# The last attention with two heads on the two partition halves

## The edit

Two heads now lie on partitions 0 to 63 and 64 to 127. Each score is four products of 64 rows for each of two heads (high by high, high by low, low by high, unit rows by shift), written to the two banks of a pair; a block is one such product for each head. Masks are products too, also those of the blocks, in four small pieces. Queries are worked in two halves of 512: four slots for the first, eight for the second. One ring of three bank pairs serves scores, blocks, latents, shifts and outputs, and each eviction takes both banks at once. The shift is prepared and loaded for each half of the queries on its own. Values are read in place, with no copy for each group, and their products come after each slot of a half instead of after whole key tiles.

```diff
+        SLOTS = [(0, j, P * j, 512 - P * j) for j in range(4)] + [(1, j, max(512, P * j), min(512, SEQ - P * j)) for j in range(TB)]
+        BLOCKS = [(3, 0), (2, 0), (1, 0), (0, 0), (4, 0), (5, 0), (6, 0), (7, 0), (7, 1), (6, 1), (5, 1), (4, 1)]
+        def small_uses(q, x):
+            return ([("shift", q, 1)] if x == 0 and q > 0 else []) + \
+                   ([("latent", q + 1, 1)] if x == 2 and q + 1 < NG else []) + \
+                   ([("output", q - 1)] if x == 3 and q > 0 else []) + \
+                   ([("shift", q + 1, 0)] if x == 5 and q + 1 < NG else []) + \
+                   ([("latent", q + 2, 0)] if x == 10 and q + 2 < NG else [])
...
+        def banks_of(use):
+            first = 2 * (PLACE[use] % 3)
+            return first, PS[:, first:first + 2, :]
...
+            def wait_for_banks(use):
+                u = PLACE[use]
+                if u >= 3:
+                    before = ORDER[u - 3]
+                    pe.wait_ge(exp1_done if before[0] == "score" else aux_free, COUNT[before])
...
             def block(q, x, m):
...
-                fill(u, lambda: pe.matmul(PS[:, bank, 0:width], lt_hl[:, k, h, i * P:(i + 1) * P],
-                                          lat_hi[:, bass.ds(b * SEQ + c * 512, width)], start=True, stop=True))
+                for half, rows in enumerate(halves):
+                    mm = pe.matmul(PS[:, first + half, 0:width], lt_hi[rows, q % 2, i // 4, m, (i % 4) * P:(i % 4 + 1) * P],
+                                   lat_hi[rows, b * SEQ + c * 512:b * SEQ + c * 512 + width], start=True, stop=not own)
+                if own:
+                    for x2 in range(2):
+                        for half, rows in enumerate(halves):
+                            skip = 64 if half != x2 else 0
+                            mm = pe.matmul(PS[:, first + half, width - P + skip:width], ident16[x2][rows, :],
+                                           query_mask[x2][rows, skip:], start=False, stop=(x2 == 1))
...
+            def scores(q, x, m):
...
-                pe.matmul(where, lat_hi[:, keys], lt_hl[:, k, h, queries], start=True, stop=False)
-                mm = pe.matmul(where, lat_lo[0:RANK + 2, keys], lt_hm[0:RANK + 2, k, h, queries],
-                               start=False, stop=(lo > 0))
-                if lo == 0:
-                    mm = pe.matmul(where[:, 0:P], ident16[:], late16[:], start=False, stop=True)
+                for n, (left, right) in enumerate(((lat_hi, lt_hi), (lat_hi, lt_lo), (lat_lo, lt_hi), (shift_unit, shift_rows))):
+                    for half, rows in enumerate(halves):
+                        mm = pe.matmul(PS[:, first + half, 0:width], left[rows, keys] if n < 3 else left[rows, :],
+                                       right[rows, q % 2, c, m, queries], start=(n == 0), stop=(n == 3 and not own))
+                if own:
+                    for x2 in range(2):
+                        for half, rows in enumerate(halves):
+                            cols = P if half != x2 else 64
+                            mm = pe.matmul(PS[:, first + half, 0:cols], ident16[x2][rows, :], key_mask[x2][rows, 0:cols],
+                                           start=False, stop=(x2 == 1))
...
+                for x in range(NS):
+                    scores(q, x, 0)
+                    if q + 1 < NG:
+                        block(q + 1, x, 0)
+                    if x > 0:
+                        values(q, x - 1)
+                    elif q > 1:
+                        values(q - 1, NS - 1)
+                    scores(q, x, 1)
+                    if q + 1 < NG:
+                        block(q + 1, x, 1)
+                    for use in small_uses(q, x):
+                        small(use)
...
             def exps(q, x, m):
+                act.activation(prob1[:, x % 2, 2 * m:2 * m + 2, 0:width], banks[:, :, 0:width],
                                ACT.Exp, scale=RANK ** -0.5).then_inc(exp1_done, 1)
...
+            def latent_rest(q, half):
+                dve.tensor_tensor(lt_lo[:, q % 2, half, :, :], banks, lt_hi[:, q % 2, half, :, :], ALU.subtract).then_inc(aux_free, 1)
...
             def block(q, x, m):
-                    ins = dve.tensor_tensor_reduce(spare[:, 0:width], PS[:, bank, 0:width], late[:, 512 - width:512],
-                                                   1.0, -3e38, ALU.add, ALU.max, accum)
+                dve.tensor_reduce(maxima1[:, q % 2, :, m, column], banks[:, :, 0:width], AX.X, ALU.max).then_inc(aux_free, 1)
...
+            def prepare_shift(q, half):
+                dve.wait_ge(aux_free, COUNT["block", q, 3 if half == 0 else NS - 1, 1])
+                if half == 1:
+                    dve.tensor_tensor(m[:, :, 4:8], m[:, :, 4:8], m[:, :, 8:12], ALU.max).then_inc(max_ready, 1)
+                dve.tensor_scalar(shift[:, k, half, :, 0, :, :], top, -1.0 / SHIFT, None, ALU.mult).then_inc(max_ready, 1)
+                dve.scalar_tensor_tensor(out=shift[:, k, half, :, 1, :, :], in0=shift[:, k, half, :, 0, :, :], scalar=-SHIFT,
+                                         in1=top, op0=ALU.mult, op1=ALU.subtract).then_inc(max_ready, 1)
```

More of the change, by code:

```diff
@@ L201, in two_layers @@
                  for rt, _ in routing]
-        prob1 = [carve(HG * w).rearrange("p (h t) -> p h t", h=HG) for w in (SEQ, SEQ - P)]
-        after = at[0]
-        at[0] -= HG * (SEQ - P)
+        prob1 = carve(2 * HG * 512).rearrange("p (k h t) -> p k h t", k=2, h=HG)
         experts.append(experts_buffers(1, len(CH1)))
[L207 to L211, removed]
         oT = carve(SEQ)
@@ L1025, in two_layers @@
[L1025 to L1115, removed]
+        (x_att1, aux_full, aux_free, lt_hi_done, score_done, exp1_done, pv1_done, oT_ready, max_ready, y_done, y_ready,
+         y_t, yT_ready, o_done, chain1, hm_ready, const1, passed_pe) = (
+            S(n) for n in ("x_att1 aux_full aux_free lt_hi_done score_done exp1_done pv1_done oT_ready max_ready y_done "
+                           "y_ready y_t yT_ready o_done chain1 hm_ready const1 passed_pe").split())
@@ new lines, in two_layers @@
+        shift_loaded = [S("shift_loaded0"), S("shift_loaded1")]
+        SLOTS = [(0, j, P * j, 512 - P * j) for j in range(4)] + [(1, j, max(512, P * j), min(512, SEQ - P * j)) for j in range(TB)]
+        NS = len(SLOTS)
+        BLOCKS = [(3, 0), (2, 0), (1, 0), (0, 0), (4, 0), (5, 0), (6, 0), (7, 0), (7, 1), (6, 1), (5, 1), (4, 1)]
+        PROLOGUE = ([("latent", 0, 0)] + [("block", 0, x, m) for x in range(4) for m in range(2)]
+                    + [("shift", 0, 0), ("latent", 0, 1)] + [("block", 0, x, m) for x in range(4, NS) for m in range(2)]
+                    + [("shift", 0, 1), ("latent", 1, 0)])
@@ new lines, in small_uses, with all_uses @@
+        def small_uses(q, x):
[4 more added lines that the diff above has]
+                   ([("latent", q + 2, 0)] if x == 10 and q + 2 < NG else [])
+        def all_uses():
+            yield from PROLOGUE
+            for q in range(NG):
+                for x in range(NS):
+                    for m in range(2):
+                        yield "score", q, x, m
+                        if q + 1 < NG:
+                            yield "block", q + 1, x, m
+                    yield from small_uses(q, x)
+            yield "output", NG - 1
@@ new lines, in two_layers @@
+        PLACE, COUNT, ORDER = {}, {}, []
+        n_scores = n_aux = 0
+        for use in all_uses():
+            PLACE[use] = len(ORDER)
+            ORDER.append(use)
+            if use[0] == "score":
+                n_scores += 1
+                COUNT[use] = n_scores
+            else:
+                n_aux += 1
+                COUNT[use] = n_aux
+        N_SCORES, N_AUX = n_scores, n_aux
+        def banks_of(use):
+            first = 2 * (PLACE[use] % 3)
+            return first, PS[:, first:first + 2, :]
@@ L1190, in block, with latent_heads @@
-            def block(q, k, u, bank, n):
+            def wait_for_banks(use):
[3 more added lines that the diff above has]
+                    pe.wait_ge(exp1_done if before[0] == "score" else aux_free, COUNT[before])
+            def latent_heads(q, half):
+                use = ("latent", q, half)
+                wait_for_banks(use)
+                b, g = group_of(q)
+                first, _ = banks_of(use)
+                cols = slice(b * SEQ + 512 * half, b * SEQ + 512 * half + 512)
+                for m in range(2):
+                    two_heads = slice((g * HG + 2 * m) * RANK, (g * HG + 2 * m + 2) * RANK)
+                    pe.matmul(PS[:, first + m, :], heads_hl[:, two_heads], lat_hi[:, cols], start=True, stop=False)
+                    mm = pe.matmul(PS[:, first + m, :], heads_hi[:, two_heads], lat_lo[:, cols], start=False, stop=True)
+                mm.then_inc(aux_full, 1)
@@ L1192, in block @@
+            def block(q, x, m):
+                use = ("block", q, x, m)
+                wait_for_banks(use)
+                i, c = BLOCKS[x]
```

(200 more changed lines are left out.)

303 lines of the change are left out of this document (94 added, 209 removed).

## The computation

```python
N_HEAD = 16; LATENT_RANK = 64                          # head_dim = 128 // 16 = 8
latent = jnp.einsum('btc,rc->btr', hidden_states, basis_w)
core_sym = 0.5 * (core + core.T)
centered = head_residual - head_residual.mean(axis=0, keepdims=True)
head_mats = core_sym[None] / float(H) + centered
lt = jnp.einsum('btr,hrs->bhts', latent, head_mats)
att = jnp.einsum('bhts,bus->bhtu', lt, latent) * (1.0 / math.sqrt(R))
att = jnp.where(causal, att, -inf)                     # causal: T = 1024 per sequence
att = softmax(att)
v = (hidden_states @ v_w.T + v_b).reshape(B, T, H, head_dim).transpose(0, 2, 1, 3)
y = (att @ v).transpose(0, 2, 1, 3).reshape(B, T, C)
y = y @ o_w.T + o_b
```

## Baseline

| what | value |
|---|---|
| time, median of 3 runs (lowest to highest) | 1409.92 us (1406.91 to 1411.06) |
| time of the profiled execution | 1409.92 us |
| span of its profile | 1408.1 us |
| TensorE (PE) busy | 1231.6 us, 87% |
| VectorE (DVE) busy | 1037.4 us, 74% |
| ScalarE (ACT) busy | 798.5 us, 57% |
| mean granted TensorE clock | 0.951 |
| scores, 128-row products (L1215) | 768, 255.0 us busy, mean 332 ns |
| scores, 66-row products (L1216) | 768, 254.1 us busy, mean 331 ns |
| mask products of the scores (L1219) | 512, 112.6 us busy, mean 220 ns |
| score blocks for the maxima (L1195) | 768, 232.5 us busy, mean 339 ns |
| values (L1236) | 1536, 163.7 us busy, mean 498 ns |
| exponentials (L1339) | 768, 346.0 us busy, mean 492 ns |

### One profiled run, no edit

One profiled execution on the slowest core, in us unless ns is written; L12 is line 12 of the kernel. 1 busy time (PEld: TensorE's weight loads), 2 busy tenths in 40 slices (PEclk: granted clock), 3 DMA queues, 4 the chain that ended last, 5 costly groups with the idle time before them and its releaser, 6 DMA issues. The chain is left out here.

```text
span 1408.1 us, 29513 instructions
## 1 busy us (share of the span) xinstructions
PE 1231.6 (87%) x8699; PEld 712.6 (51%) x8700; DVE 1037.4 (74%) x3004; ACT 798.5 (57%) x1887; POOL 340.6 (24%) x339
## 2 busy tenths in 40 slices
PE   5677799998984567899999999999999999999997
PEld 4455577775663312377774444444444444444435
DVE  6845477875667898766666888788888888888843
ACT  4445366665443506655555666566665566655764
POOL 0077544444674067500001010011110111101130
PEclk9889999999997858999999999999999999999998
DMA  9422121111111013222220000000000000000002
GB/s 317 190 92 93 47 58 56 56 56 38 44 48 57 0 43 103 74 58 61 61 60 22 2 9 5 5 9 9 9 7 4 8 9 9 7 3 9 9 24 60
DMA packets 65677, 64.55 MB, mean 46 GB/s; under 512 B 11280, under 2 KB 57048, under 8 KB 65456
## 3 DMA queue, kind: packets, MB, share of 16 engines
q1 hardware_dynamic: 55056, 37.16, 8.9%
q0 software_dynamic: 10528, 26.23, 5.8%
HBM read 33.86 MB, written 29.23 MB: 45 GB/s over the span
## 5 line engine op out<-in xcount | busy, mean ns | idle before, releaser
L1339 ACT ACTIVATE arena<-PS 128x384 f32<-128x384 f32 (+3 forms) x768 | 346.0, 492 | 214.1 <-PE PS L1219 193.0
L1215 PE MATMUL PS<-arena 128*128 128x384 f16 (+3 forms) x768 | 255.0, 332 | 8.9 <-ACT arena L1339 7.3
L1195 PE MATMUL PS<-arena 128*128 128x512 f16 (+3 forms) x768 | 232.5, 339 | 31.2 <-DVE arena L1403 16.6
L1216 PE MATMUL PS<-arena 66*128 66x384 f16 (+3 forms) x768 | 254.1, 331 | 0.0
L364 POOL DMA_INDIRECT gat<-slots_out,slot x64 | 60.5, 945 | 719.3 <-DVE X L1012 540.1
L1423 DVE TENSOR_REDUCE maxima<-PS 128x1 f32<-128x512 f32 x256 | 160.1, 682 | 9.8 <-PE PS L1195 9.8
L510 PE MATMUL PS<-weights,xeT 128*128 x852 | 162.9, 328 | 4.2 <-ACT xeT L658 0.6
L351 POOL DMA_INDIRECT slots_in<-XN,slot x128 | 131.9, 1030 | 134.4 <-DVE slot L870 87.2
L1236 PE MATMUL PS<-arena 128*32 128x512 f32 (+3 forms) x1536 | 163.7, 498 | 0.4 <-ACT arena L1339 0.4
L1215 PEld LDWEIGHTS PS<-arena 128*128 128x128 f16 x768 | 74.8, 97 | 146.0 <-ACT arena L1339 85.9
L1195 PEld LDWEIGHTS PS<-arena 128*128 128x128 f16 x768 | 74.5, 98 | 138.7 <-DVE maxima L1423 35.5
(11 more groups left out here) (177 smaller groups left out, 2054.9 us busy)
## 6 DMA issues: line engine op xcount, KB each, us to landing
slots_in<-gat POOLq DMA_DIRECT2D x2, 4608.0 KB, 22.4
xe<-slots_in SPq DMA_DIRECT2D x142, 64.0 KB, 1.8
slots_out<-ye SPq DMA_DIRECT2D x142, 64.0 KB, 1.5
arena<-in_w_in SPq DMA_DIRECT2D x4, 816.0 KB
arena<-in_b_in SPq DMA_DIRECT2D x1, 3264.0 KB, 21.0
arena<-in_w SPq DMA_DIRECT2D x4, 704.0 KB, 4.3
X<-in_x SPq DMA_DIRECT2D x4, 512.0 KB, 6.3
slots_in<-XN,slot POOLq DMA_INDIRECT x128, 2.2
```

The costliest lines, as they stand in the source:

```text
L1195: fill(u, lambda: pe.matmul(PS[:, bank, 0:width], lt_hl[:, k, h, i * P:(i + 1) * P], lat_hi[:, bass.ds(b * SEQ + c * 512, width)], start=T ...
L1215: pe.matmul(where, lat_hi[:, keys], lt_hl[:, k, h, queries], start=True, stop=False)
L1216: mm = pe.matmul(where, lat_lo[0:RANK + 2, keys], lt_hm[0:RANK + 2, k, h, queries], start=False, stop=(lo > 0))
L1339: act.activation(prob1[j % 2][:, h, lo:lo + width], PS[:, e % 3, 0:width], ACT.Exp, scale=RANK ** -0.5).then_inc(exp1_done, 1)
```

## Timing with the edit

New time over old: 1.0193, so slower.

The changed kernel takes 1435.83 us (median of 4 runs, 1434.76 to 1437.26) against 1408.41 us for the kernel before beside it: a ratio of 1.0193 (95% interval 1.0172 to 1.0215), or 27.4 us more. Its profiled execution has a span of 1435.5 us.

A forecast was written before the change was run, and what follows sets the result against it. TensorE was taken to set the pace. Per group, 3.1 us saved against 7.2 us of waits replacing 2.2 us, plus 1 us of loads and turns, gave 2.9 us more, 43 us over fifteen: 1450 us, range 1380 to 1505.

The forecast's parts named there:

- 64-row products run side by side: In the score blocks for the maxima, two 64-row products run together, so columns fall from 18432 to 9216 a group.
- saving of 3.1 us a group: On TensorE, fewer block columns, partly offset by net mask changes, leave 7168 columns less a group, 3.1 us.
- 1 us for weight loads and turns of the array: On TensorE, weight loads of narrow products and twice as many turns to 32-column products add about 1 us a group.
- new waits of 7.2 us a group: TensorE waits in each group: 1.6 us for score pairs, 2.4 us for two latents, 3.2 us for two shifts.
- 2.2 us of waiting that they replace: TensorE's idleness in a group before the change, about 2.2 us, which the new 7.2 us of waits replace.
- 43 over fifteen: Attention groups become some 2.9 us longer each, which over fifteen groups is 43 us.

## Afterwards

### Why the prediction was right, and which terms were off

The forecast was 1450 us, slower, between 1380 and 1505; the kernel took 1435.83 us, 27.4 us more than before. The direction and the mechanism (new waits of TensorE outweigh the columns saved) hold. That it came so close is in part luck: two errors of opposite sign cancel.

**The main cause.** The cause of the slowdown is that TensorE, which sets the pace, was made to wait at four places of every group of heads and at one of the last step: twice before it turns the softmax shift (1.9 and 1.7 us beyond the work), twice after a latent (1.3 us each), and 7.2 us before the shift of the last step. With VectorE's preparation of the shift moved ahead, and TensorE's order untouched, the kernel took 1402.45 us. With the latents moved between wide products alone it took 1423.28 us. With both it took 1379.78 us, 28.7 us less than the kernel before the change (ratio 0.9789, 0.9771 to 0.9806), on the same products. The waits, with the drops of the clock beside them, therefore cost at least 56 us, twice the whole loss.

**That 64-row products run side by side: right.** Two of 512 columns take 0.21 us from start to start, as one 128-row product did. With each pair of block products computed twice the kernel took 46 us more than the changed one. Some 8 us of that came with a lower granted clock in five groups, so the columns saved lie on the path and are worth some 38 us.

**The saving of 3.1 us a group, less 1 us for weight loads and turns of the array: right in sum, wrong in parts.** By the starts of products at full clock, the kernel before does 39.0 us of work in a group (scores 15.6, their masks 1.9, blocks 7.8, latents 1.7, values 10.6, outputs and shift 1.3 us) and the kernel after 36.6 us (15.8, 1.4, 3.9 with 1.4 of masks, 1.7, 10.6, and 1.8 us for the rest). The difference is 2.4 us, against 2.1 us in the sum. The loads do not show: six 64-row products of 128 columns take 0.18 us, as their columns ask. Nor do the values turn the array twice as often. Both kernels have twelve batches of values a group, and the prediction had not counted those of the kernel before. The turns themselves are seen: 0.31 us from a block to a batch where it is 0.21 us to another product of its shape, and 0.31 us as well from a latent's 128-row product to a 64-row one of the same type. The Trainium skill, in "TensorEngine Tiling (Array Packing)", section "Tiling Modes", says that changing the tiling mode drains TensorE. The trace agrees: each of these turns costs 0.10 us.

**The new waits of 7.2 us a group: right.** A group takes 44.45 us, which leaves 7.8 us over the work: shifts 3.7, latents 2.6, and score pairs 1.4 us.

**The 2.2 us of waiting that they replace: the step that failed.** It was read from idle time, and the record of a 512-column product runs some 0.16 us past the start of its successor, so short waits vanish in it. In the kernel before, for example, these two 128-column products stand 0.35 us apart with no idle time shown, where such a product costs 0.06 us:

```profile
1351.36 0.22 PE L1219 MATMUL PS<-late,ident 128*128 128x128 bf16 x1
1351.71 0.23 PE L1215 MATMUL PS<-arena 128*128 128x128 f16 x1
```

By the starts the kernel before had 43.56 less 39.0, or 4.5 us, of which 0.3 us are two stretches of half clock in thirteen groups. With that in its place the sum is 3.3 us more waiting less 2.4 us less work, 0.9 us a group, where the prediction had 2.9 us; over fourteen groups that is 12 us, and not 43 over fifteen.

**What was not in the sum: the last step and the experts.** The last step became 12 us longer, since the shift's preparation stands behind the combining of expert rows on VectorE, and that waits for transfers; 6 us at half clock follow, which cost some 3 us. Around the experts some 3 to 4 us were lost, by what is left over. They began at 589 to 590 us in the changed kernel and in the two with shifts moved ahead, each time after a wait for the first rows (4.65, 8.80 and 9.40 us), so whatever those kernels saved ahead of that point was worth nothing. The kernel before had a slot of the next step to do in that time. The two errors, 31 us too much in the groups and 15 us too little outside them, partly cancel, which is luck, and the forecast came out 14 us high.

### What to carry to other kernels

When a change doubles the size of an eviction, go through the order of the engine that sets the pace and, for each buffer it meets again, set the work ahead of that meeting against the whole chain that frees it: the small uses with two engines in the chain, or with one queue behind a large reduction, cost more here than all the products saved. Split such a use into its preparation, as early as its inputs are there, and its use, and look in the queue of the preparing engine for anything that waits on a transfer. Read waits from the distances between starts, at known prices per product, and not from the idle time that the profile gives.

### What the runs showed of the hardware

- Two 64-row fp16 products of 512 columns into two banks cost 0.21 us together, and four mask pieces of 64 and 128 columns 0.085 us.
- One instruction evicts a pair of banks: 1.02 us on ScalarE and 1.23 us on VectorE for 1024 columns, against 0.60 and 0.68 us for 512.
- The granted clock fell to half for some 3 us at a time although TensorE had waited only about 2 us just before: in seven of thirteen groups with the latents moved alone or the block masks doubled, and in five with the block products doubled, at a cost of 1.3 to 1.6 us each time. In the kernel before it fell in two of thirteen groups, with no idle time over 0.84 us in the 6 us before. In the changed kernel it stayed at 1.00 through thirteen groups with two waits of 1.7 and 1.9 us in each. What decides was not settled.
